# Expert rows multiplied by their gates in the jobs and added to x in memory by accumulating row stores, with row gathers issued ahead of row stores

## The chip, the cores and the metric

One NeuronCore of one Trainium2 chip runs the whole program. The metric is the device time of one execution in microseconds (us).

## What is computed

A macaron block on x of shape 8 x 512 x 256, which is T = 4096 tokens of D = 256 numbers in fp32: a feed-forward half step, an attention step, and the same feed-forward half step again.

```python
x = x + 0.5 * ffn(layernorm(x))
x = x + attention(layernorm(x))       # gated linear attention, 4 heads, chunks of 64
x = x + 0.5 * ffn(layernorm(x))       # the same weights again

# ffn, E = 8 experts of H = 512, TOP_K = 2
probs = softmax(flat @ router_w + router_b)
weights = zeros.at[token, topk_idx].add(topk_probs)
shared = gelu(flat @ sw1 + sb1) @ sw2 + sb2
expert = gelu(flat @ rw1[e] + rb1[e]) @ rw2[e] + rb2[e]
out = shared + sum over e of expert * weights[:, e]
```

## The kernel before

x stays in SBUF as `k.x`, 32 tiles of 128 tokens; a group is four tiles (512 tokens), and there are G = 8 groups. Matmul operands are split in a high and a low part, so each product is three matmuls.

**One ffn.** First all groups are normalised, turned and routed; the normalised rows go to memory (`xn_rows`, 1 KB a token, line 402). Then TensorE runs the shared expert over the eight groups (`first(group(g))`, `second(g)`), while VectorE writes out a chain of small operations between the groups' work (`shared(g)`: `base`, `low`, `add`): it counts tokens per expert, gives each of the 8192 pairs of token and expert a slot, and makes the tables `job_expert`, `pair_gate` (lines 770 to 780), `slot_outs` (which row of memory a slot's result goes to) and `slot_tokens` (which token a slot reads, line 792). `tokens_ready` releases the gathers.

**The jobs.** 23 jobs follow in a cycle of three: full, full, half (512, 512 and 256 slots of one expert). GpSimd gathers a job's rows with one indirect DMA for each 128 slots into `rows_in` (`gather`, line 371). TensorE's order for job j is `job_first(j)`, `turn(j + 1)` (transposes, line 892), `job_second(j - 1)` (line 873). VectorE's is `w1_low(j + 2)`, `job_low(j + 1)`, `low(j)`, `w2_low(j + 1)`, `take(j - 1)`; `take` (line 596) adds the bias to the sums in PSUM and writes `rows_out`, after a wait that the stores of the job before have landed, since `rows_out` is there once. The next `job_second` waits for `take` to have emptied PSUM (`out_taken`). GpSimd then stores the rows to `slot_y` in memory, one indirect DMA for each 128 rows (`store`, line 379); each pair has its own row there, 2 x 4096 rows in all. Its queue is written out by hand: the gathers of four jobs, and then

```python
            for n in range(JOBS):
                store(Job(0, n))
                if n + CYCLE + 1 < JOBS:
                    gather(Job(0, n + CYCLE + 1))     # CYCLE = 3
```

**After the jobs.** The rows in `slot_y` are multiplied by their gates and added to `k.x` elsewhere. After the first ffn this is done by attention (`add_outputs`, line 1223): 1 MB of `slot_y` for each of the eight sequences b is loaded and added in eight VectorE operations. Those of sequences 0 and 1 stand ahead of attention's loop, those of b + 2 inside the slots c = 1 to 3 of sequence b (in slots of the last two sequences there are none). After the second ffn `combine` does it: eight loads of 1 MB (line 966), 64 VectorE operations (line 996) and eight stores to the output (line 981).

Of the kernel before, what the change touches and what calls it, by code (L numbers as in the profile page):

```python
# [14 lines left out]
P = 128  # L15
F32 = mybir.dt.float32
F32R = mybir.dt.float32r
BF16 = mybir.dt.bfloat16
U32 = mybir.dt.uint32
# [4 lines left out]
T = 4096  # L24
D = 256
# [10 lines left out]
SLOTS = GN  # L36

# [81 lines left out]
def constants(nc, k, dram):  # L119

    with ExitStack() as ctx:
# [30 lines left out]
        def _(pool):  # L152
            pool.memset(k.ident[:, :], 0.0).then_inc(zeroed, 1)
            pool.memset(k.neg_half[:, :], -0.5).then_inc(zeroed, 1)
            pool.iota(k.spare_rows[:, :], pattern=[[0, -(-COLS // GT)], [P, GT]], base=TOP * T + 1, channel_multiplier=1,
# [91 lines left out]
def ffn(nc, k, dram, w, name):  # L247
# [9 lines left out]
    with ExitStack() as ctx:  # L257
# [14 lines left out]
        rows_in = [sb("rows_in0", [P, GT, D])]  # L272
        rows_out = sb("rows_out", [P, GT, D])
        rows_in += [sb(f"rows_in{at}", [P, GT // 2 if at == CYCLE - 1 else GT, D]) for at in range(1, CYCLE)]
# [7 lines left out]
        pair_int = sb("pair_int", [P, COLS], U32)  # L282
# [47 lines left out]
        rows_stored, based = sem("rows_stored"), sem("based")  # L330
        b2_loaded = [sem(f"b2_loaded{at}") for at in range(CYCLE)]
# [15 lines left out]
        xn_groups = dram["xn_rows"].rearrange("(g t p) d -> g p t d", t=GT, p=P)  # L347

        @block.gpsimd
        def _(pool):  # L350
# [15 lines left out]
            def gather(j):  # L366

                if j.number >= CYCLE:
                    wait_apart(pool, k, turned, j.number - CYCLE + 1)
                for t in range(j.tiles):  # L370
                    pool.indirect_dma_start(rows_in[j.at][:, t, :], None, dram["xn_rows"],  # L371
                                            bass.IndirectOffsetOnAxis(ap=k.slot_tokens[:, j.cols + t:j.cols + t + 1], axis=0)
                                            ).then_inc(rows_loaded[j.at], 16)

            def store(j):

                for t in range(j.tiles):
                    wait_apart(pool, k, out_taken, GT * (G + j.number) + GT // j.tiles * (2 * (t // 2) + 2))
                    pool.indirect_dma_start(dram["slot_y"],  # L379
                                            bass.IndirectOffsetOnAxis(ap=k.slot_outs[:, j.cols + t:j.cols + t + 1], axis=0),  # L380
                                            rows_out[:, t, :], None).then_inc(rows_stored, 16)

            pool.wait_ge(tokens_ready, 1)
            for p in range(2):
                wait_apart(pool, k, kept[p], 16 * (G // 2))
            for n in range(CYCLE + 1):
                gather(Job(0, n))
            for n in range(JOBS):
                store(Job(0, n))
                if n + CYCLE + 1 < JOBS:  # L390
                    gather(Job(0, n + CYCLE + 1))
            pool.wait_ge(rows_stored, 16 * Job(0, JOBS).tiles_before)

        @block.sync
        def _(sp):
# [26 lines left out]

            sp.wait_ge(tables_ready, 1)
# [104 lines left out]
        def _(dve):  # L528
# [213 lines left out]
            shared(4)  # L742
            def owners(out, numbers, ends):
# [26 lines left out]
            dve.wait_ge(exp_out, 1)  # L770
            link(dve.tensor_reduce(total[:, :], probs[:, :, :], AX_X, ALU.add))
            link(dve.reciprocal(total[:, :], total[:, :]))
            link(dve.tensor_tensor(probs[:, :, :], probs[:, :, :], total[:, :].unsqueeze(2).to_broadcast([P, TILES, E]),
                                   ALU.mult))
            dve.wait_ge(chosen_done, 1)
            link(dve.scalar_tensor_tensor(out=k.gate[:, :, :], in0=probs[:, :, :], scalar=0.5, in1=chosen[:, :, :],
                                          op0=ALU.mult, op1=ALU.mult))
            dve.tensor_tensor(picked[:, 0, :, :], k.gate[:, :, :], best[:, :, :], ALU.mult)
            link(dve.tensor_tensor(picked[:, 1, :, :], k.gate[:, :, :], next_best[:, :, :], ALU.mult))
            link(dve.tensor_reduce(k.pair_gate[:, :, :], picked[:, :, :, :], AX_X, ALU.add))  # L780
# [7 lines left out]
            dve.scalar_tensor_tensor(out=spare[:, :], in0=pair_row[:, :], scalar=-1.0, in1=spare[:, :], op0=ALU.add, op1=ALU.add)  # L788
            link(dve.tensor_scalar(pair_row[:, :], pair_row[:, :], -1.0, 0.0, ALU.add, ALU.max))
            dve.tensor_copy(k.slot_outs[:, :], spare[:, :])  # L790
            link(dve.tensor_copy(pair_int[:, :], pair_row[:, :]))
            dve.tensor_scalar(k.slot_tokens[:, :], pair_int[:, :], 1, None, ALU.logical_shift_right).then_inc(tokens_ready, 1)
            base(G - 2)
# [154 lines left out]
def combine(nc, k, dram, name, stores):  # L948

    R = 4  # L950
    with ExitStack() as ctx:  # L951
        got = ctx.enter_context(nc.sbuf_tensor(f"{name}_got", [P, R, GT, TOP, D], F32))
        got_in = [nc.alloc_semaphore(f"{name}_got_in{r}") for r in range(R)]
        added = nc.alloc_semaphore(f"{name}_added")
        half_added = nc.alloc_semaphore(f"{name}_half_added")
        stored = nc.alloc_semaphore(f"{name}_stored")
        block = ctx.enter_context(nc.Block())
        y_rows = dram["slot_y"][0:TOP * T].rearrange("(g t p a) d -> g p t a d", t=GT, p=P, a=TOP)
        out_rows = dram["out"].rearrange("b n d -> (b n) d").rearrange("(g t p) d -> g p t d", t=GT, p=P)

        @block.sync
        def _(sp):
            def load(g, r, reuse):
                if reuse:
                    sp.wait_ge(added, GT * (g - R + 1))
                sp.dma_start(got[:, r, :, :, :], y_rows[bass.ds(g, 1)].rearrange("o p t a d -> p (o t) a d")  # L966
                             ).then_inc(got_in[r], 16)

            for r in range(R):
                load(r, r, False)  # L970
            with sp.Fori(1, G // R) as q:
                for r in range(R):
                    load(R * q + r, r, True)

        @block.scalar
        def _(act):
            if not stores:
                return
            with act.Fori(0, G) as g:
                act.wait_ge(added, GT * (g + 1))  # L980
                act.dma_start(out_rows[bass.ds(g, 1)].rearrange("o p t d -> p (o t) d"), k.x[:, bass.ds(GT * g, GT), :]
                              ).then_inc(stored, 16)
            act.wait_ge(stored, 16 * G)

        @block.vector
        def _(dve):
            with dve.Fori(0, G // R) as q:  # L987
                for r in range(R):
                    g = R * q + r
                    dve.wait_ge(got_in[r], 16 * (q + 1))  # L990
                    for a, done in ((0, half_added), (1, added)):
                        for t in range(GT):
                            if a:
                                dve.wait_ge(half_added, GT * g + t + 1)  # L994
                            xt = k.x[:, GT * g + t, :]
                            dve.scalar_tensor_tensor(out=xt, in0=got[:, r, t, a, :],  # L996
                                                     scalar=k.pair_gate[:, a, bass.ds(GT * g + t, 1)],
                                                     in1=xt, op0=ALU.mult, op1=ALU.add).then_inc(done, 1)


def attention(nc, k, dram):
# [9 lines left out]
    with ExitStack() as ctx:  # L1011
# [18 lines left out]
        expert_out = sb("expert_out", [P, GT, TOP, D])  # L1030
# [49 lines left out]
        expert_out_in, first_added, both_added = sem("expert_out_in"), sem("first_added"), sem("both_added")  # L1080
# [50 lines left out]
        def _(sp):  # L1131
            y_rows = dram["slot_y"][0:TOP * T].rearrange("(g t p a) d -> g p t a d", t=GT, p=P, a=TOP)

            def load_outputs(b, reuse):
                if reuse:
                    sp.wait_ge(both_added, b)
                sp.dma_start(expert_out[:, :, :, :], y_rows[bass.ds(b, 1)].rearrange("o p t a d -> p (o t) a d")
                             ).then_inc(expert_out_in, 16)

            load_outputs(0, False)  # L1140
# [7 lines left out]
            with sp.Fori(1, B) as b:  # L1148
                load_outputs(b, True)
# [64 lines left out]
        def _(dve):  # L1214
            def add_outputs(b, part):

                dve.wait_ge(expert_out_in, 16 * b + 16)
                pairs = [(a, t) for a in range(TOP) for t in range(GT)]
                for a, t in pairs[part]:
                    if (a, t) == (1, 0):  # L1220
                        dve.wait_ge(first_added, b + 1)
                    xt = k.x[:, GT * b + t, :]
# [563 lines left out]
```

## Time and profile before

| what | us |
|---|---|
| median of 3 runs | 1385.01 (1384.3 to 1387.13) |
| the profiled execution, its own time | 1383.98 |
| its span, first to last instruction | 1382.2 |
| jobs of the first ffn, from the first turn to the last row store | 160 to 455 |
| attention, from its first load | 462 |
| jobs of the second ffn, to the last row store | 1045 to 1338 |
| combine, from its first load to the end | 1345 to 1382 |

The profile gives, for each engine, when its instructions ran and what ended the idle time before them. PE is TensorE, DVE is VectorE, ACT is ScalarE, POOL is GpSimd, SPq the queue of DMAs that SyncE issues. The terms of the change are differences of such times.

### The profile page before, as it was taken

What the parts mean: (1) busy time and instruction counts of PE and PEld (TensorE: products, weight loads), DVE (VectorE), ACT (ScalarE), POOL (GpSimd) and SP (SyncE); (2) the same over time, 40 slices, a digit from 0 to 9 for tenths busy, and PEclk for the clock granted to TensorE, in tenths of its full rate; (3) what the DMA queues carried; (4) which work ended last, traced back from release to release, by engine and by line L of the source; (5) the groups of instructions that cost most, each with busy time, mean ns of one, the idle gap of its engine ahead of it and who ended that gap; (6) DMA issues with size and microseconds to landing.
All of it is one profiled execution on the core that took longest, in us unless ns stands there. A gap on an engine that the chain in (4) does not pass through costs nothing. (4 is left out here: it accounts for less than half of the span.)

```text
span 1382.2 us, 22312 instructions
## 1 busy us (share of the span) xinstructions
PE 1149.1 (83%) x7009; PEld 1031.8 (75%) x7009; DVE 933.5 (68%) x1847; ACT 681.3 (49%) x1124; POOL 517.0 (37%) x530
## 2 busy tenths in 40 slices
PE   4899799998997089889988998699997999989840
PEld 4798688888886078777777777597986888878840
DVE  5799555555553387987887786677894555555527
ACT  3444366666563146455555555244444666656510
POOL 3200436666553342333233333230003566656530
PEclk9699899999998589999999999857998999999975
DMA  6100235555452300000000000030003455555429
GB/s 217 61 1 16 88 132 171 179 181 183 162 172 84 137 31 32 31 0 30 30 8 23 1 1 1 30 107 16 1 16 122 164 179 178 178 156 191 140 72 350
DMA packets 88136, 133.90 MB, mean 97 GB/s; under 512 B 9060, under 2 KB 57096, under 8 KB 88072
## 3 DMA queue, kind: packets, MB, share of 16 engines
q1 hardware_dynamic: 68256, 87.84, 19.0%
q0 software_dynamic: 14976, 40.91, 9.3%
q10 hardware_dynamic: 4840, 4.36, 0.9%
q8 instruction: 33, 0.54, 0.2%
q14 instruction: 31, 0.25, 0.1%
HBM read 100.05 MB, written 33.03 MB: 96 GB/s over the span
## 5 line engine op out<-in xcount | busy, mean ns | idle before, releaser
L873 PE MATMUL ffn_out_ps<-ffn_w_hi,ffn_h_hi 128*128 128x256 f32 x880 | 261.5, 297 | 7.8 <-DVE ffn_w_lo L243 7.7
L371 POOL DMA_INDIRECT ffn_rows_in<-xn_rows,slot_tokens x156 | 165.1, 1058 | 247.7 <-issue 246.8
L873 PE MATMUL ffn_out_ps<-ffn_w_lo,ffn_h_hi 128*128 128x256 f32 x880 | 256.7, 292 | 0.0
L873 PE MATMUL ffn_out_ps<-ffn_w_hi,ffn_h_lo 128*128 128x256 f32 x880 | 256.3, 291 | 0.0
L379 POOL DMA_INDIRECT slot_y<-ffn_rows_out,slot_outs x156 | 169.1, 1084 | 225.0 <-DVE ffn_rows_out L596 187.2
L491 ACT ACTIVATE ffn_h_hi<-ffn_h 128x512 fp32r<-128x512 f32 (+1 forms) x248 | 143.9, 584 | 140.8 <-PE ffn_out_ps L873 139.1
L565 DVE TENSOR_TENSOR ffn_h_lo<-ffn_h,ffn_h_hi 128x512 fp32r<-128x512 f32 (+1 forms) x248 | 151.1, 629 | 80.3 <-ACT ffn_h_hi L491 78.7
L873 PEld LDWEIGHTS ffn_out_ps<-ffn_w_hi,ffn_h_hi 128*128 128x128 f32 x880 | 177.7, 202 | 10.3 <-DVE ffn_w_lo L243 8.7
L873 PEld LDWEIGHTS ffn_out_ps<-ffn_w_lo,ffn_h_hi 128*128 128x128 f32 x880 | 177.3, 201 | 0.6
L873 PEld LDWEIGHTS ffn_out_ps<-ffn_w_hi,ffn_h_lo 128*128 128x128 f32 x880 | 176.7, 201 | 0.0
L482 ACT ACTIVATE ffn_h<-ffn_hid_ps,job_b 128x512 f32<-128x512 f32 (+1 forms) x184 | 112.1, 621 | 77.7 <-PE ffn_hid_ps L860 64.0
L860 PE MATMUL ffn_hid_ps<-ffn_jobT_hi,ffn_w_hi 128*128 128x512 f32 (+1 forms) x368 | 133.3, 362 | 5.0 <-issue 5.0
L238 DVE TENSOR_TENSOR ffn_w_lo<-ffn_w_in,ffn_w_hi 128x1024 fp32r<-128x1024 f32 x46 | 56.4, 1225 | 119.0 <-ACT ffn_w_hi L230 119.0
L860 PE MATMUL ffn_hid_ps<-ffn_jobT_lo,ffn_w_hi 128*128 128x512 f32 (+1 forms) x368 | 132.9, 361 | 0.0
L860 PE MATMUL ffn_hid_ps<-ffn_jobT_hi,ffn_w_lo 128*128 128x512 f32 (+1 forms) x368 | 132.5, 360 | 0.0
L1184 POOL TENSOR_SCALAR attn_o_mean<-attn_o_sum 128x4 f32<-128x4 f32 x32 | 14.6, 456 | 235.0 <-DVE attn_o_sum L1354 235.0
L892 PE MATMUL ffn_turn_ps<-ident,ffn_rows_in 128*128 128x128 f32 x312 | 51.4, 313 | 53.5 <-DMA ffn_rows_in<-xn_rows,slot_tokens 53.4
L892 PEld LDWEIGHTS ffn_turn_ps<-ident,ffn_rows_in 128*128 128x128 f32 x312 | 41.4, 160 | 62.6 <-DMA ffn_rows_in<-xn_rows,slot_tokens 59.4
L571 DVE TENSOR_TENSOR ffn_jobT_lo<-ffn_turn_ps,ffn_jobT_hi 128x1024 fp32r<-128x1024 f32 (+1 forms) x46 | 48.6, 1057 | 51.6 <-ACT ffn_jobT_hi L497 51.6
L860 PEld LDWEIGHTS ffn_hid_ps<-ffn_jobT_hi,ffn_w_hi 128*128 128x128 f32 x368 | 70.6, 192 | 15.1 <-issue 5.7
L860 PEld LDWEIGHTS ffn_hid_ps<-ffn_jobT_hi,ffn_w_lo 128*128 128x128 f32 x368 | 70.3, 191 | 10.5
L860 PEld LDWEIGHTS ffn_hid_ps<-ffn_jobT_lo,ffn_w_hi 128*128 128x128 f32 x368 | 70.5, 192 | 9.1
(285 smaller groups left out, 2694.3 us busy)
## 6 DMA issues: line engine op xcount, KB each, us to landing
ffn_w_in<-in_rw SPq DMA_DIRECT2D x92, 512.0 KB, 3.5
xn_rows<-ffn_early SPq DMA_DIRECT2D x16, 512.0 KB, 2.9
attn_expert_out<-slot_y SPq DMA_DIRECT2D x8, 1024.0 KB, 5.6
ffn_combine_got<-slot_y SPq DMA_DIRECT2D x8, 1024.0 KB, 9.8
ffn_b_in<-in_rb SPq DMA_DIRECT2D x46, 128.0 KB, 3.7
x<-in_x SPq DMA_DIRECT2D x4, 1024.0 KB, 6.8
out_x<-x ACTq DMA_DIRECT2D x8, 512.0 KB, 9.2
ffn_rows_in<-xn_rows,slot_tokens POOLq DMA_INDIRECT x156, 3.6
```

Source lines behind the costliest of these rows:

```text
L238: dve.tensor_tensor(self.w1_lo[:, :, :], self.w1_in[:, :, :], self.w1_hi[:, :, :].bitcast(F32), ALU.subtract).then_inc(self.w1_split, 1)
L371: pool.indirect_dma_start(rows_in[j.at][:, t, :], None, dram["xn_rows"], bass.IndirectOffsetOnAxis(ap=k.slot_tokens[:, j.cols + t:j.cols + ...
L379: pool.indirect_dma_start(dram["slot_y"], bass.IndirectOffsetOnAxis(ap=k.slot_outs[:, j.cols + t:j.cols + t + 1], axis=0), rows_out[:, t, ...
L482: act.activation(h32[:, c, 0:width], hid_ps[:, c % HB, 0:width], ACT.Gelu, bias=bias(c)).then_inc(gelu_done, 1)
L491: act.activation(h_hi[:, c, 0:width], h32[:, c, 0:width], ACT.Copy).then_inc(h_hi_done, 1)
L565: dve.tensor_tensor(h_lo[:, c, 0:width], h32[:, c, 0:width], h_hi[:, c, 0:width].bitcast(F32), ALU.subtract).then_inc(h_split, 1)
L571: dve.tensor_tensor(jobT_lo[:, :, 0:width], turn_ps[:, :, 0:width], jobT_hi[:, :, 0:width].bitcast(F32), ALU.subtract).then_inc(job_split, 1)
L860: last = pe.matmul(hid_ps[:, c % HB, 0:width], w1[:, kd, c * P:(c + 1) * P], x, start=(n == 0), stop=(n == len(passes) - 1))
L873: last = pe.matmul(out_ps[:, t // 2, (t % 2) * D:(t % 2 + 1) * D], h[:, c, t * P:(t + 1) * P], w2[:, c, :], start=(c == 0 and n == 0 and t ...
L892: last = pe.transpose(turn_ps[:, kd, t * P:(t + 1) * P], rows_in[j.at][:, t, kd * P:(kd + 1) * P], k.ident[:, :])
L1184: pool.tensor_scalar(o_mean[:, :], o_sum[:, :], 1.0 / DV, EPS, ALU.mult, ALU.add).then_inc(mean_done, 1)
```

## The change

- A row of `xn_rows` and of `rows_in` becomes 258 numbers long: the 256 of the normalised token and its two gates. The gates are worked out earlier in VectorE's chain (after group 4 in place of after group 5's and the last chunk of slots) and written to the last two columns by one DMA of SyncE (`gate_rows`); the first gather waits for it.
- A new tensor `sums` in memory has a row for each token. GpSimd writes x there, one plain DMA a group, as soon as the shared expert is added to it (`begin`).
- In each job VectorE picks each slot's gate from the gathered row (`pick`, two small operations), and `take` multiplies the rows in `rows_out` by it (two operations for a full job, one for a half).
- `store` adds the rows to `sums` with an accumulating indirect DMA. A job's stores wait on GpSimd until those of the job before have landed.
- GpSimd's order becomes gather(n + 4), then store(n).
- `add_outputs` and `combine` go. Attention loads x from `sums`, 512 KB for each sequence; after the second ffn four DMAs copy `sums` to the output, memory to memory.

```diff
             def gather(j):
                 if j.number >= CYCLE:
+                    pool.wait_ge(gates_picked, j.number - CYCLE + 1)
                     wait_apart(pool, k, turned, j.number - CYCLE + 1)
...
+            def begin(g):
+                pool.wait_ge(out_taken, GT * (g + 1))
+                pool.dma_start(sum_groups[g], k.x[:, GT * g:GT * (g + 1), :]).then_inc(begun, 16)
+
             def store(j):
+                if j.number == 0:
+                    wait_apart(pool, k, tokens_ready, 2)
+                    wait_apart(pool, k, begun, 16 * G)
+                else:
+                    wait_apart(pool, k, rows_stored, 16 * j.tiles_before)
                 for t in range(j.tiles):
-                    wait_apart(pool, k, out_taken, GT * (G + j.number) + GT // j.tiles * (2 * (t // 2) + 2))
-                    pool.indirect_dma_start(dram["slot_y"],
+                    wait_apart(pool, k, rows_ready, GT * j.number + GT // j.tiles * (2 * (t // 2) + 2))
+                    pool.indirect_dma_start(dram["sums"],
                                             bass.IndirectOffsetOnAxis(ap=k.slot_outs[:, j.cols + t:j.cols + t + 1], axis=0),
-                                            rows_out[:, t, :], None).then_inc(rows_stored, 16)
+                                            rows_out[:, t, :], None, compute_op=ALU.add).then_inc(rows_stored, 16)
+            for g in range(G - 2):
+                begin(g)
             pool.wait_ge(tokens_ready, 1)
             for p in range(2):
                 wait_apart(pool, k, kept[p], 16 * (G // 2))
+            wait_apart(pool, k, gates_kept, 16)
             for n in range(CYCLE + 1):
                 gather(Job(0, n))
+            for g in range(G - 2, G):
+                begin(g)
             for n in range(JOBS):
-                store(Job(0, n))
                 if n + CYCLE + 1 < JOBS:
                     gather(Job(0, n + CYCLE + 1))
+                store(Job(0, n))
...
+            sp.wait_ge(gates_made, 1)
+            sp.dma_start(gate_rows, pair_gate[:, :, :]).then_inc(gates_kept, 16)
             sp.wait_ge(tables_ready, 1)
...
             def take(j, reuse):
                 dve.wait_ge(b2_loaded[j.at], 16 * j.cycle + 16)
                 if reuse:
                     wait_apart(dve, k, rows_stored, 16 * j.tiles_before)
+                dve.wait_ge(gates_picked, j.number + 1)
                 n, share = j.tiles, GT // j.tiles
                 for a in range(n // 2):
...
+                for a in range(n // 2):
+                    dve.wait_ge(out_taken, GT * (G + j.number) + share * (2 * a + 2))
+                    pair = rows_out[:, 2 * a:2 * a + 2, :]
+                    dve.tensor_tensor(pair, pair, job_gate[j.at][:, 2 * a:2 * a + 2].unsqueeze(2).to_broadcast([P, 2, D]),
+                                      ALU.mult).then_inc(rows_ready, 2 * share)
+
+            def pick(j):
+                dve.wait_ge(rows_loaded[j.at], 16 * j.tiles_at + 16 * j.tiles)
+                dve.tensor_tensor(side_gate[j.at][:, 0:j.tiles, :], rows_in[j.at][:, 0:j.tiles, D:ROW],
+                                  slot_side[:, bass.ds(j.cols, j.tiles), :], ALU.mult).then_inc(gates_masked, 1)
+                dve.wait_ge(gates_masked, j.number + 1)
+                dve.tensor_reduce(job_gate[j.at][:, 0:j.tiles], side_gate[j.at][:, 0:j.tiles, :], AX_X, ALU.add
+                                  ).then_inc(gates_picked, 1)
...
             dve.tensor_scalar(k.slot_tokens[:, :], pair_int[:, :], 1, None, ALU.logical_shift_right).then_inc(tokens_ready, 1)
...
+            dve.tensor_copy(k.slot_outs[:, :], spare[:, :]).then_inc(tokens_ready, 1)
+            pick(Job(0, 0))
             base(G - 2)
             w.w1_low(dve, 1)
             low(G - 1)
...
             def job(j):
                 w.w1_low(dve, j.number + 2)
                 job_low(j.ahead(1))
+                pick(j.ahead(1))
                 low(G + j.number, j.width)
...
-def combine(nc, k, dram, name, stores):
+def finish(nc, k, dram):
...
+        sums = dram["sums"][0:T].rearrange("(q p r) d -> q p (r d)", q=4, p=P)
+        out = dram["out"].rearrange("b n d -> (b n) d").rearrange("(q p r) d -> q p (r d)", q=4, p=P)
         @block.sync
         def _(sp):
+            for q in (0, 2):
+                sp.dma_start(out[q], sums[q]).then_inc(stored, 16)
+            sp.wait_ge(stored, 32)
...
         @block.scalar
         def _(act):
+            for q in (1, 3):
+                act.dma_start(out[q], sums[q]).then_inc(also_stored, 16)
+            act.wait_ge(also_stored, 32)
...
-            load_outputs(0, False)
+            sum_groups = dram["sums"][0:T].rearrange("(g t p) d -> g p t d", t=GT, p=P)
+            def load(b):
+                if b:
+                    sp.wait_ge(x_loaded, 16 * b)
+                sp.dma_start(k.x[:, GT * b:GT * (b + 1), :], sum_groups[b]).then_inc(x_loaded, 16)
+            load(0)
...
-                if c and more > 1:
-                    add_outputs(b + 2, (slice(0, 3), slice(3, 6), slice(6, 8))[c - 1])
...
-            add_outputs(0, slice(0, 8))
             statistics(0)
...
-            add_outputs(1, slice(0, 8))
             dve.wait_ge(const_ready, 2)
```

## Rows read from the trace of the kernel before

**Rows 1.** Whole span, the page: busy time and share of TensorE, instructions.
```profile
PE 1149.1 (83%) x7009; PEld 1031.8 (75%) x7009; DVE 933.5 (68%) x1847; ACT 681.3 (49%) x1124; POOL 517.0 (37%) x530
```

**Rows 2.** Whole span, waits: engine, line, releaser, us in total, times, longest.
```profile
PE ffn_turn_ps L892 <- DMA ffn_rows_in<-xn_rows,slot_tokens: 53.4, 17, 5.7
```

**Rows 3.** Windows of one job cycle each: us, busy, PEclk, DMA, GB/s; first ffn.
```profile
288.10:321.20 33.10, 30.95 (x214) 28.45 (x213) 19.91 (x26) 21.83 (x37) 21.64 (x21) 1.00 0.57 186
...
sum 212.50, PE 193.69 PEld 178.95 DVE 120.79 ACT 131.40 POOL 125.04; mean PE 32.28 PEld 29.82 DVE 20.13 ACT 21.90 POOL 20.84
```

**Rows 4.** Six windows of one job cycle each, second ffn: their sum.
```profile
sum 212.30, PE 193.29 PEld 178.47 DVE 120.66 ACT 131.47 POOL 125.71; mean PE 32.22 PEld 29.75 DVE 20.11 ACT 21.91 POOL 20.95
```

**Rows 5.** Timeline of one cycle, first ffn: start us, us, instruction, idle before.
```profile
265.28 1.00 POOL L379 DMA_INDIRECT slot_y<-ffn_rows_out,slot_outs  x1 [3.61 <-DVE ffn_rows_out L596]
...
270.55 0.99 POOL L371 DMA_INDIRECT ffn_rows_in<-xn_rows,slot_tokens  x1 [0.30 <-issue]
...
273.23 1.28 DVE L596 TENSOR_TENSOR ffn_rows_out<-ffn_out_ps,ffn_b_in 128x512 f32<-128x512 f32 x2
274.44 0.95 POOL L371 DMA_INDIRECT ffn_rows_in<-xn_rows,slot_tokens  x1 [0.30 <-issue]
...
278.27 1.97 PE L892 MATMUL ffn_turn_ps<-ident,ffn_rows_in 128*128 128x128 f32 x8 [2.23 <-DMA ffn_rows_in<-xn_rows,slot_tokens]
```

**Rows 6.** All gathers of line 371: issue to landing.
```profile
DMA to landing us min/median/max: 2.6/3.6/7.1
```

**Rows 7.** Timeline, start of the first ffn's jobs.
```profile
149.94 0.20 DVE L792 TENSOR_SCALAR slot_tokens<-ffn_pair_int 128x78 uint32<-128x78 uint32 x1
...
151.19 1.22 DVE L238 TENSOR_TENSOR ffn_w_lo<-ffn_w_in,ffn_w_hi 128x1024 fp32r<-128x1024 f32 x1
151.25 2.25 POOL L371 DMA_INDIRECT ffn_rows_in<-xn_rows,slot_tokens  x1 [100.40 <-issue]
...
160.45 1.97 PE L892 MATMUL ffn_turn_ps<-ident,ffn_rows_in 128*128 128x128 f32 x8 [5.37 <-DMA ffn_rows_in<-xn_rows,slot_tokens]
...
164.90 0.77 PE L860 MATMUL ffn_hid_ps<-ffn_jobT_hi,ffn_w_hi 128*128 128x512 f32 x1 [2.48 <-issue]
```

**Rows 8.** Timeline, first ffn: first operation of the tables, and the gates in VectorE's chain.
```profile
118.51 0.17 DVE L749 TENSOR_TENSOR ffn_single_number<-is_full,ffn_end 128x23 f32<-128x23 f32 x1
...
140.42 0.41 DVE L771 TENSOR_REDUCE ffn_total<-ffn_early 128x32 f32<-128x256 f32 x1
...
142.97 0.69 DVE L780 TENSOR_REDUCE pair_gate<-ffn_early 128x64 f32<-128x512 f32 x1
```

**Rows 9.** DMA issues: KB each, us to landing.
```profile
attn_wgk<-in_Wgk SPq DMA_DIRECT2D x1, 4.0 KB, 6.8
```

**Rows 10.** Timeline, end of the second ffn's jobs and start of combine.
```profile
1325.15 0.39 PE L873 MATMUL ffn_out_ps<-ffn_w_hi,ffn_h_hi 128*128 128x256 f32 x1 [3.83 <-DVE ffn_w_lo L243]
...
1337.39 0.97 POOL L379 DMA_INDIRECT slot_y<-ffn_rows_out,slot_outs  x1 [0.30 <-issue]
1344.69 19.14 SPq L966 DMA_DIRECT2D ffn_combine_got<-slot_y  x8
```

**Rows 11.** Window of combine: columns as in rows 3.
```profile
1344.70:1382.20 37.50, 0.00 (x0) 0.00 (x0) 25.69 (x64) 0.00 (x0) 0.00 (x0) 0.50 0.91 336
```

**Rows 12.** Timeline, VectorE at attention's start.
```profile
467.66 3.38 DVE L1223 SCALAR_TENSOR_TENSOR x<-attn_expert_out,pair_gate,x 128x256 f32<-128x256 f32 x8 [17.67 <-DMA attn_expert_out<-slot_y]
...
474.73 5.57 DVE L1245 TENSOR_SCALAR attn_xn<-x,attn_mean_var,attn_rstd 128x256 f32<-128x256 f32 x4 [1.61 <-POOL attn_rstd L1168]
...
486.39 6.27 DVE L1223 SCALAR_TENSOR_TENSOR x<-attn_expert_out,pair_gate,x 128x256 f32<-128x256 f32 x8
```

**Rows 13.** Timeline, the split that ends sequences 5, 6 and 7's preparation.
```profile
731.84 0.70 DVE L1253 CAST attn_xT_hi<-attn_xT 128x1024 fp32r<-128x1024 f32 x1 [0.95 <-ACT attn_xT L1449]
...
781.42 0.69 DVE L1253 CAST attn_xT_hi<-attn_xT 128x1024 fp32r<-128x1024 f32 x1 [0.96 <-ACT attn_xT L1449]
...
829.99 0.69 DVE L1253 CAST attn_xT_hi<-attn_xT 128x1024 fp32r<-128x1024 f32 x1 [0.97 <-ACT attn_xT L1449]
```

More of the change, by code:

```diff
@@ L281, in ffn @@
         pair_row, spare = sb("pair_row", [P, COLS]), sb("spare", [P, COLS])
-        pair_int = sb("pair_int", [P, COLS], U32)
+        pair_int, side_int = sb("pair_int", [P, COLS], U32), sb("side_int", [P, COLS], U32)
+        token = sb("token", [P, COLS])
+        slot_side = sb("slot_side", [P, COLS, TOP])
+        pair_gate = sb("pair_gate", [P, TILES, TOP])
+        side_gate = [sb(f"side_gate{at}", [P, GT, TOP]) for at in range(CYCLE)]
+        job_gate = [sb(f"job_gate{at}", [P, GT]) for at in range(CYCLE)]
         HB = 4
@@ L742, in _ @@
             shared(4)
+            dve.wait_ge(exp_out, 1)
+            link(dve.tensor_reduce(total[:, :], probs[:, :, :], AX_X, ALU.add))
+            link(dve.reciprocal(total[:, :], total[:, :]))
+            link(dve.tensor_tensor(probs[:, :, :], probs[:, :, :], total[:, :].unsqueeze(2).to_broadcast([P, TILES, E]),
+                                   ALU.mult))
+            dve.wait_ge(chosen_done, 1)
+            link(dve.scalar_tensor_tensor(out=k.gate[:, :, :], in0=probs[:, :, :], scalar=0.5, in1=chosen[:, :, :],
+                                          op0=ALU.mult, op1=ALU.mult))
+            dve.tensor_tensor(picked[:, 0, :, :], k.gate[:, :, :], best[:, :, :], ALU.mult)
+            link(dve.tensor_tensor(picked[:, 1, :, :], k.gate[:, :, :], next_best[:, :, :], ALU.mult))
+            dve.tensor_reduce(pair_gate[:, :, :].rearrange("p t a -> p a t"), picked[:, :, :, :], AX_X, ALU.add
+                              ).then_inc(gates_made, 1)
             def owners(out, numbers, ends):
@@ L769, in _ @@
             name_slots(3)
[L770 to L780, printed above, removed]
             shared(6)
@@ L945, in _ @@
             job_second(Job(0, JOBS - 1))
-def combine(nc, k, dram, name, stores):
-    R = 4
+def finish(nc, k, dram):
     with ExitStack() as ctx:
[L952 to L956, printed above, removed]
+        stored = ctx.enter_context(nc.semaphore("sums_stored"))
+        also_stored = ctx.enter_context(nc.semaphore("sums_also_stored"))
@@ L975, in _ @@
         @block.scalar
         def _(act):
[L977 to L998, printed above, removed]
+            for q in (1, 3):
+                act.dma_start(out[q], sums[q]).then_inc(also_stored, 16)
@@ L1147, in _ @@
             sp.dma_start(bgk[:, :], dram["bgk"].rearrange("(o h) -> o h", o=1).to_broadcast([P, NH])).then_inc(loaded, 16)
-            with sp.Fori(1, B) as b:
-                load_outputs(b, True)
+            for b in range(1, B):
+                load(b)
             sp.wait_ge(loaded, 64)
@@ L1214, in _ @@
         def _(dve):
[L1215 to L1222, printed above, removed]
-                    last = dve.scalar_tensor_tensor(out=xt, in0=expert_out[:, t, a, :], scalar=k.pair_gate[:, a, bass.ds(GT * b + t, 1)],
-                                                    in1=xt, op0=ALU.mult, op1=ALU.add)
-                    if (a, t) in ((0, GT - 1), (1, GT - 1)):
-                        last.then_inc((first_added, both_added)[a], 1)
             def statistics(b):
-                wait_apart(dve, k, both_added, b + 1)
+                wait_apart(dve, k, x_loaded, 16 * b + 16)
                 for t in range(GT):
@@ L1755, in macaron @@
                 if part == parts[-1]:
-                    combine(nc, k, dram, f"{part}_combine", True)
+                    finish(nc, k, dram)
         if parts[-1] == "attn":
```

48 lines of the change are left out of this document (19 added, 29 removed).

## The prediction

> **What bounds the kernel now.** I read the page first: TensorE is busy 83% of the span [rows 1], so what it waits for comes next. The view of waits names one wait that the change touches: transposes of gathered rows (line 892), 53.4 us in 17 waits [rows 2]. Then windows of one job cycle each (full, full, half), cut at the half job's first store. The best cycle of the first ffn took 33.1 us with TensorE busy 30.95 us at the full clock; six cycles took 212.5 us in the first ffn and 212.3 in the second [rows 3, 4], so 35.4 a cycle. The reader should see that the same work needs 31.0 us on TensorE and that even the best cycle has a wait in it.
>
> The timeline shows why. GpSimd spends about 1.30 us from one indirect DMA to the next: gathers start at 270.55 and, three later, at 274.44 [rows 5]. It starts the four stores of a job at 265.28, and only behind them the gathers, whose rows TensorE takes at 278.27 after waiting 2.23 us [rows 5]. So in these stages the gather ends last, because it stands behind a store in a queue written by hand. Outside the jobs three stretches have TensorE still: the first gather (5.37 us idle, [rows 7]), attention's start, and combine, 37.5 us with no matmul [rows 11].
>
> The sums below are made against the profiled execution, 1383.98 us (span 1382.2 and 1.8 around it); it is 1.0 us below the median of the runs, which I add back at the end.
>
> **A. Gathers ahead of stores.** gather(n + 4) now goes out behind store(n - 1), a whole job (6 to 13 us) earlier. What it waits for itself is early enough: job n + 1 is turned, and picked, before `take(n - 1)` in VectorE's order, hence before store(n - 1). The largest wait in the rows is 5.7 us [rows 2], so a gather that starts a job earlier is no longer late. What is late next is either TensorE itself (31.0 us a cycle) or the loop of stores: `take` adds (two operations of 0.64 us [rows 5]), then multiplies (two more), the store is issued, its rows land, and only then may the next `take` and the next store go. With pitch p from one indirect store to the next and landing time L of the last, the loop is for a full job 2.3 + 3p + L (two adds, one multiply, 0.4 of waits; the second multiply lies under the first stores) and for a half job 1.7 + p + L. A cycle is thus 6.3 + 7p + 3L. GpSimd alone needs 10p + 10 x 1.3 a cycle.
>
> Neither p nor L of an accumulating store is in this trace. Bounds for p: below 1.30, the plain one [rows 5]; above 2.6, twice that, an estimate for a row that must be read as well as written. Bounds for L: below 2.6, the fastest gather [rows 6]; above 7.3, what lies between the last plain store's issue and the next stage's first load [rows 10]. I take p = 1.4 and L = 4.5: the nearest row is the plain indirect DMA with the same 128 rows (1.30; gathers land in 3.6 us in the median), and one further read of memory comes on top. The loop is 6.3 + 9.8 + 13.5 = 29.6 and GpSimd 27.0, both under 31.0. The legs are uneven and VectorE has two multiplies and the pick (two operations of about 0.2 [rows 7, 8] and a wait: 0.5) more for each full job, so I put the cycle at 32.0: 3.4 us less, in 12 cycles, **-41 us**. VectorE's 20.1 us of work a cycle [rows 3] becomes about 25, still below 32; that cover is what makes the multiplies cost nothing here.
>
> **B. Start of the jobs, twice.** `tokens_ready` stays at 150.1 [rows 7]. Ahead of the gathers in GpSimd's queue now stands `begin(5)`, released by the same addition that precedes the tables; a plain DMA from GpSimd isn't in the trace: below it costs nothing, above 4 us (its 512 rows at an indirect DMA's 128 a us); I take 1. Then `pick(Job 0)` stands in VectorE's order ahead of `base`, `w1_low`, `low` and waits for the first gather. Before, all three ran while the rows were on their way, and rows landed to first product took 164.90 - 160.45 = 4.45 us [rows 7]. Now behind the landing come pick 0.5, `base` and `w1_low` 1.2 each [rows 7], four `low` at 0.64, and `job_low` at 1.2: 6.7. So 2.3 + 1 is lost, say **+3.5 each, +7**. `begin(6)` and `begin(7)` stand ahead of gather(4), which has three jobs of time. The gates' DMA (4096 pieces of 8 bytes) starts after the gates' 3.2 us [rows 8], which now stand at 118.5, and has until 151.25: 29 us. Small pieces: 4 KB in 256 pieces landed in 6.8 us [rows 9], which bounds it between 6.8 and, if all of that were the pieces, 16 x 6.8 = 109 us. I take 15, hidden under the slots' tables.
>
> **C. End of the jobs, twice.** `w2_low` of the last job stands behind `take(21)`'s two new multiplies, and TensorE waits for exactly it, 3.83 us now [rows 10]: +1.3. The last rows are multiplied too: +1.4. The last stores wait for those of job 21 to land (about +1), and land later themselves (+0.9, from 3.6 to 4.5). **+4.5 each, +9.**
>
> **D. Combine becomes a copy.** 37.5 us [rows 11] go. The copy moves 4.19 MB. Below: at combine's 336 GB/s [rows 11] with each byte counted once, 12.5 us and the fastest landing's 2.6 [rows 6], 15. Above: each byte crosses memory twice, and combine's rate counts its reads and writes together: 25 and 2.6, 27.6. Both ends are the same row read in two ways; I take 22, a little nearer to the upper, which counts as the row does: **-15.5**. At the lower end the sum would be 1323. The Trainium skill (DMA: Bandwidth & Descriptors, "Latency and other measured facts") gives 214 GB/s per direction for copies between tensors in memory; by it, an estimate from that page, the copy is 19.6 us and the sum about 1330. No copy of this kind is in the trace of before.
>
> **E. Attention.** Its eight additions for sequence 0 go (3.38 us, on the path to the first statistics [rows 12]). The load is half as large (about -1). `scale` took 5.57 us while GpSimd split weights; four operations of its size take 1.7 by the additions' 0.42 each [rows 12]. It now runs before that split: about -4, or 0 if another operation meets the split instead. The second eight (6.27 us [rows 12]) stand ahead of the first gate logits: -2 of it, since TensorE had other products. In the loop I don't have to guess: from split to split sequence 5, with additions, takes 781.42 - 731.84 = 49.58 us and sequence 6, without, 829.99 - 781.42 = 48.57 [rows 13]. So each of six sequences gives 1.0 though it loses 8 x 0.42 = 3.4 us of VectorE's work. Start 8 to 10 (range 4 to 11), loop 6: **-14**.
>
> **The sum.** -41 + 7 + 9 - 15.5 - 14 = -54.5: 1329.5 for the profiled execution, about **1330** as a median. That the rows written in the first part lie 1032 bytes apart, and that the shared expert's part gains a few small operations while it loses two ahead of `tokens_ready`, I cost at nothing: the former is waited for two groups later, the latter lie in VectorE's wait for the first gather.
>
> **Rivals.**
> *The stores become the late part, but below today's cycle.* With p = 1.7 and L = 5.5 the loop is 6.3 + 11.9 + 16.5 = 34.7 a cycle; A gives 0.7 x 12 = 8, and the rest -13.5: 1384 - 21.9 + 1.0 = 1363. For it: loop and TensorE are only 1.4 us apart by my own numbers. Against: half jobs leave time to catch up.
> *The stores are slow, and the kernel is slower than before.* It decides from a cycle of 35.4 + 13.5/12 = 36.5, that is 7p + 3L = 30.2. With p doubled to 2.6 GpSimd alone needs 39.0 a cycle: +43 - 13.5, about 1415. For it: memory must be read before each sum is written, and nothing in this trace shows it done fast. Against: a plain store's row is one of many in flight, and the DMA share of a cycle is 0.57 [rows 3].
> *The gates' store is late.* If its pieces took 60 us it would end at 182 and each ffn would lose 30: 1390; 109 us gives 1490. The Trainium skill (DMA: Bandwidth & Descriptors, "Specifications") says that pieces under 512 bytes are read, changed and written back, which speaks for slow ones; the 6.8 us of [rows 9] neither shows nor excludes it.
> *The order does nothing*, because a store that waits for its predecessor to land holds the gather behind it: A is 0, 1371. Against it, the gather stands a whole job further ahead.
>
> **Chances and range.** Forecast (1300 to 1348) 0.62; stores late but below today's cycle (1348 to 1385) 0.20; slow stores 0.12; late gates 0.04; no effect of the order 0.02. The range is 1300 to 1385: it leaves out the slower cases (0.16) and little below, since all of A (TensorE's 31.0, -53), B and C at half (-8) and the copy's lower bound (-7) together, about 1303, is nearly its lower end. Faster by over 0.2% (what a measurement of this kernel can tell from no change) 0.82, within it 0.03, slower 0.15.
>
> **What the next profile would show.** Right: line 892's wait falls from 53.4 us to the two first gathers (about 15), a cycle is 31 to 33 us at clock 1.00, the end behind the last store is a copy of 15 to 27 us, split to split 48.6 in attention. Wrong: TensorE waits at line 873 for `take`, `take` for stores to land, or GpSimd's indirect stores take 2 us and more.

## The result and the profile after

The changed kernel takes 1458.74 us (median of 4 runs, 1457.45 to 1466.37) against 1385.47 before: a ratio of 1.0539 (95% interval 1.0502 to 1.0577), slower by some 73 us where 1330 was forecast. Its profiled execution has a span of 1455.7 us.

The page's first part, and its row for GpSimd's queue of DMAs (packets, MB, share of the 16 engines' time):

```profile
PE 1181.0 (81%) x7009; PEld 1060.9 (73%) x7009; DVE 937.6 (64%) x1897; ACT 681.1 (47%) x1124; POOL 634.1 (44%) x546
...
q0 software_dynamic: 32256, 49.46, 18.5%
```

TensorE runs the same 7009 matmuls as in [rows 1] and is busy 32 us longer with them; GpSimd is busy 117 us longer than the 517.0 us it had. Windows of one job cycle each, first ffn, and the sum of five:

```profile
265.00:307.50 42.50, 34.92 (x219) 32.17 (x219) 23.84 (x38) 21.97 (x36) 28.82 (x20) 0.90 0.62 145
...
sum 209.80, PE 171.55 PEld 158.03 DVE 117.70 ACT 108.18 POOL 137.05; mean PE 34.31 PEld 31.61 DVE 23.54 ACT 21.64 POOL 27.41
```

A cycle takes 42.0 us against 35.4 in [rows 3], and 42.5 in the second ffn (212.4 us for five). Stage by stage, the two ffns' jobs take 308.0 and 314.8 us from the first row store to the last, against 260.2 and 259.1: 103.5 us more, of which twelve cycles at 6.6 to 7.1 us are some 80. The first stores come 2.4 and 3.0 us later in their ffn, attention gives back 14.1 and the copy 21.3. Together that is 73.5 us, the difference of the two spans, so the loss arises in the jobs. The view of waits says where:

```profile
POOL sums L401 <- DVE ffn_rows_out L631: 164.7, 45, 7.7
DVE ffn_rows_out L626 <- DMA sums<-ffn_rows_out,slot_outs: 162.8, 28, 7.9
...
PE ffn_out_ps L925 <- DVE ffn_rows_out L626: 103.4, 26, 5.6
```

The wait for gathered rows in [rows 2] is no longer among the large ones. In its place stands a ring: `take`'s adds (line 626) wait 162.8 us for stores to land, the stores wait 164.7 us for `take`'s multiplies (line 631), and TensorE's `job_second` (line 925) waits 103.4 us for `take` to empty PSUM. One turn of it in the timeline, a full job and then the start of a half one:

```profile
289.64 1.29 DVE L626 TENSOR_TENSOR ffn_rows_out<-ffn_out_ps,ffn_b_in 128x512 f32<-128x512 f32 x2 [6.59 <-DMA sums<-ffn_rows_out,slot_outs]
...
290.85 1.28 DVE L631 TENSOR_TENSOR ffn_rows_out<-ffn_rows_out,ffn_job_gate 128x512 f32<-128x512 f32 x2
...
290.98 0.58 PE L925 MATMUL ffn_out_ps<-ffn_w_hi,ffn_h_hi 128*128 128x256 f32 x1 [4.31 <-DVE ffn_rows_out L626]
...
292.35 2.41 POOL L401 DMA_INDIRECT sums<-ffn_rows_out,slot_outs  x1 [5.13 <-DVE ffn_rows_out L631]
...
293.07 0.41 PE L925 MATMUL ffn_out_ps<-ffn_w_hi,ffn_h_hi 128*128 128x256 f32 x1
...
295.06 1.70 POOL L401 DMA_INDIRECT sums<-ffn_rows_out,slot_outs  x1 [0.30 <-issue]
...
297.07 1.55 POOL L401 DMA_INDIRECT sums<-ffn_rows_out,slot_outs  x1 [0.30 <-issue]
298.92 1.92 POOL L401 DMA_INDIRECT sums<-ffn_rows_out,slot_outs  x1 [0.30 <-issue]
...
305.23 0.69 DVE L626 TENSOR_TENSOR ffn_rows_out<-ffn_out_ps,ffn_b_in 128x512 f32<-128x512 f32 x1 [5.81 <-DMA sums<-ffn_rows_out,slot_outs]
...
307.54 1.81 POOL L401 DMA_INDIRECT sums<-ffn_rows_out,slot_outs  x1 [1.60 <-DVE ffn_rows_out L631]
...
309.66 1.58 POOL L401 DMA_INDIRECT sums<-ffn_rows_out,slot_outs  x1 [0.31 <-issue]
```

Read the starts: `take` at 289.64, its first store 2.71 us later, four stores in 6.57 us (2.19 from one to the next, where plain indirect DMAs went out every 1.30 [rows 5]), and 6.31 us from the last store's start to the next `take`. That is 15.6 us for a full job, whose share of TensorE's 31 us a cycle, by its slots (512 of 1280), is about 12.4.

Outside the jobs: start of the jobs, attention's start and two of its splits, the last job, and the copy.

```profile
151.28 0.20 DVE L835 TENSOR_SCALAR slot_tokens<-ffn_pair_int 128x78 uint32<-128x78 uint32 x1
...
152.67 1.07 POOL L383 DMA_INDIRECT ffn_rows_in<-xn_rows,slot_tokens  x1 [1.66 <-DVE slot_outs L842]
...
516.22 1.41 DVE L1237 BATCH_NORM_STATS2 attn_stats<-x 128x6 f32<-128x256 f32 x4 [18.45 <-DMA x<-sums]
...
519.78 1.38 DVE L1251 TENSOR_SCALAR attn_xn<-x,attn_mean_var,attn_rstd 128x256 f32<-128x256 f32 x4 [1.63 <-POOL attn_rstd L1187]
...
524.62 4.13 DVE L1259 CAST attn_xT_hi<-attn_xT 128x1024 fp32r<-128x1024 f32 x1 [2.33 <-ACT attn_xT L1451]
...
817.53 0.69 DVE L1259 CAST attn_xT_hi<-attn_xT 128x1024 fp32r<-128x1024 f32 x1 [0.96 <-ACT attn_xT L1451]
...
866.10 0.69 DVE L1259 CAST attn_xT_hi<-attn_xT 128x1024 fp32r<-128x1024 f32 x1 [0.95 <-ACT attn_xT L1451]
...
1414.09 0.58 PE L925 MATMUL ffn_out_ps<-ffn_w_hi,ffn_h_hi 128*128 128x256 f32 x1 [5.04 <-DVE ffn_w_lo L244]
...
1432.22 1.55 POOL L401 DMA_INDIRECT sums<-ffn_rows_out,slot_outs  x1 [0.30 <-issue]
1439.51 1.24 SPq L1012 DMA_DIRECT2D out_x<-sums  x2
```

The window of the copy (columns as in [rows 3]), to set beside combine's 37.50 us [rows 11]:

```profile
1439.50:1455.70 16.20, 0.00 (x0) 0.00 (x0) 0.00 (x0) 0.00 (x0) 0.00 (x0) 0.50 0.78 259
```

### The profile page after: what moved, and what is told of

Same layout as the page of the kernel before. It is cut to its first block and busy times, and to the rows that moved or that the text cites. A ratio compares the mean times of both kernels' runs of the same rounds, so it can differ in the third digit from the quotient of the medians.

```text
span 1455.7 us, 22367 instructions
## 1 busy us (share of the span) xinstructions
PE 1181.0 (81%) x7009; PEld 1060.9 (73%) x7009; DVE 937.6 (64%) x1897; ACT 681.1 (47%) x1124; POOL 634.1 (44%) x546
## 3 DMA queue, kind: packets, MB, share of 16 engines
q0 software_dynamic: 32256, 49.46, 18.5%
## 5 line engine op out<-in xcount | busy, mean ns | idle before, releaser
L925 PE MATMUL ffn_out_ps<-ffn_w_hi,ffn_h_hi 128*128 128x256 f32 x880 | 275.9, 314 | 116.0 <-DVE ffn_rows_out L626 103.4
L401 POOL DMA_INDIRECT sums<-ffn_rows_out,slot_outs x156 | 280.8, 1800 | 198.5 <-DVE ffn_rows_out L631 164.7
L925 PEld LDWEIGHTS ffn_out_ps<-ffn_w_hi,ffn_h_hi 128*128 128x128 f32 x880 | 189.2, 215 | 125.6 <-DVE ffn_rows_out L626 76.2
L925 PE MATMUL ffn_out_ps<-ffn_w_lo,ffn_h_hi 128*128 128x256 f32 x880 | 269.8, 307 | 0.0
L925 PE MATMUL ffn_out_ps<-ffn_w_hi,ffn_h_lo 128*128 128x256 f32 x880 | 269.2, 306 | 0.0
L925 PEld LDWEIGHTS ffn_out_ps<-ffn_w_lo,ffn_h_hi 128*128 128x128 f32 x880 | 190.6, 217 | 0.5
L925 PEld LDWEIGHTS ffn_out_ps<-ffn_w_hi,ffn_h_lo 128*128 128x128 f32 x880 | 189.4, 215 | 0.0
L626 DVE TENSOR_TENSOR ffn_rows_out<-ffn_out_ps,ffn_b_in 128x512 f32<-128x512 f32 x78 | 50.8, 685 | 181.7 <-DMA sums<-ffn_rows_out,slot_outs 162.8
L1203 POOL TENSOR_SCALAR attn_o_mean<-attn_o_sum 128x4 f32<-128x4 f32 x32 | 14.6, 456 | 231.9 <-DVE attn_o_sum L1360 231.9
L390 POOL DMA_DIRECT2D sums<-x x16 | 12.8, 798 | 213.7 <-DVE x L614 213.7
L511 ACT ACTIVATE ffn_h<-ffn_hid_ps,b 128x512 f32<-128x512 f32 x64 | 43.6, 690 | 65.9 <-PE ffn_hid_ps L912 58.9
```

What stands on the lines that cost most here:

```text
L390: pool.dma_start(sum_groups[g], k.x[:, GT * g:GT * (g + 1), :]).then_inc(begun, 16)
L401: pool.indirect_dma_start(dram["sums"], bass.IndirectOffsetOnAxis(ap=k.slot_outs[:, j.cols + t:j.cols + t + 1], axis=0), rows_out[:, t, :] ...
L511: act.activation(h32[:, c, 0:width], hid_ps[:, c % HB, 0:width], ACT.Gelu, bias=bias(c)).then_inc(gelu_done, 1)
L925: last = pe.matmul(out_ps[:, t // 2, (t % 2) * D:(t % 2 + 1) * D], h[:, c, t * P:(t + 1) * P], w2[:, c, :], start=(c == 0 and n == 0 and t ...
L1203: pool.tensor_scalar(o_mean[:, :], o_sum[:, :], 1.0 / DV, EPS, ALU.mult, ALU.add).then_inc(mean_done, 1)
```

## Experiments

Theory A: the accumulating store is slower than a plain one (about 2.2 us from one to the next, and 5.8 to 7.0 us from a job's last store to the `take` that waits for its landing, by kind of job), and with one `rows_out` buffer that closes a loop of `take`, stores and landing which is longer than TensorE's work. The rivals are named with each run, and each ratio is to the kernel before as it ran beside that run (1377.86 or 1376.46 us).

**Plain stores.** The stores overwrite; so the additions to x are left out of the output.

```diff
-  rows_out[:, t, :], None, compute_op=ALU.add).then_inc(rows_stored, 16)
+  rows_out[:, t, :], None).then_inc(rows_stored, 16)
```

> The changed kernel with plain row stores to the same rows in place of accumulating ones; the additions are left out. Theory A (the accumulating store's own issue time and landing, in a loop through the single buffer of outgoing rows, set the job cycle of 42 us): stores issue every 1.3 us and land 3 us after the last, the loop falls under TensorE's 31, a cycle takes 31 to 33 us and the kernel 1325 to 1350. Theory B (the multiplies, picks and added waits make the loop slow, whatever the store): a cycle stays over 38 us and the kernel over 1410.

Measured: 1310.52 us, ratio 0.9513 (0.9495 to 0.9532), below even the range expected. Five cycles of the first ffn:

```profile
255.00:415.00 160.00, 152.29 (x1048) 140.08 (x1048) 117.58 (x185) 105.49 (x177) 112.98 (x94) 1.00 0.60 186
```

And `take`'s wait for landing, 162.8 us in the changed kernel:

```profile
DVE ffn_rows_out L626 <- DMA sums<-ffn_rows_out,slot_outs: 16.0, 19, 3.4
```

A cycle is 32.0 us, the size that step A gave it, at the full clock, with multiplies, picks and all waits in place, so theory B falls. One keyword is worth 0.10 of the time before, some 142 us. Everything else of the change together makes the kernel faster. The queue's packets fall from 32,256 to 17,280 at the same 49.46 MB: the additions account for the other 14,976.

**The order alone.** The kernel before, with only the gather put ahead of the store.

```diff
             for n in range(JOBS):
-                store(Job(0, n))
                 if n + CYCLE + 1 < JOBS:
                     gather(Job(0, n + CYCLE + 1))
+                store(Job(0, n))
```

> The kernel before, with gather(n + 4) ahead of store(n) as the only edit. Theory A: the wait for gathered rows at the transposes falls from 53 us to the two first gathers, a cycle from 35.4 to 31 to 32.5 us, the kernel to 1335 to 1350. Rival (the stores are then late instead, or the transfers collide): waits for the buffer of outgoing rows take its place, and the time stays at 1370 to 1390.

Measured: 1331.99 us, ratio 0.9675 (0.9653 to 0.9696), a little better than expected.

```profile
246.80:403.20 156.40, 153.22 (x1058) 141.63 (x1057) 98.80 (x130) 106.75 (x180) 102.65 (x95) 1.00 0.63 189
```

31.3 us a cycle with TensorE busy 30.6: there is next to nothing left to wait for. The wait for gathered rows, 53.4 us in [rows 2], is left to the two first gathers, as the prediction said:

```profile
PE ffn_turn_ps L892 <- DMA ffn_rows_in<-xn_rows,slot_tokens: 9.2, 2, 5.3
```

Of the versions here that leave no work out it is the fastest, ahead of both kernels.

**The old order in the changed kernel.** The same two lines swapped back.

```diff
             for n in range(JOBS):
+                store(Job(0, n))
                 if n + CYCLE + 1 < JOBS:
                     gather(Job(0, n + CYCLE + 1))
-                store(Job(0, n))
```

> The changed kernel with store(n) ahead of gather(n + 4), as before the change. Theory A: the stores are paced by their own landing, so they start no earlier without gathers in front of them; the gathers are later but a cycle is 42 us long: 1450 to 1490. Theory C (gathers in front of the stores on GpSimd's queue delay the stores and make the loop long): faster than the changed kernel, under 1435.

Measured: 1468.24 us, ratio 1.0655 (1.0628 to 1.0682). Set against 1.0539, the order is worth 0.012 of the time before, 16 us, where it was worth 0.033 on its own. With the old order TensorE waits for gathered rows again:

```profile
PE ffn_turn_ps L944 <- DMA ffn_rows_in<-xn_rows,slot_tokens: 115.0, 29, 8.6
```

Its wait for `take` (103.4 us) is no longer among the large ones, and `take` waits 87.1 us for landing in place of 162.8. So the gathers stand in the loop too when they are issued behind slow stores; the order changes which wait TensorE meets, and the time little. That the slow stores are behind both is argued from these waits and not shown by a run of its own.

**Three buffers.** `rows_out` three times (two of them in memory that `lane_is` no longer needs); `take` waits for the job two before in place of the last one. A job's stores still wait for those of the job before to land.

```diff
-  wait_apart(dve, k, rows_stored, 16 * j.tiles_before)
+  wait_apart(dve, k, rows_stored, 16 * j.ahead(-1).tiles_before)
...
-  rows_out[:, t, :], None, compute_op=ALU.add).then_inc(rows_stored, 16)
+  rows_out[j.at][:, t, :], None, compute_op=ALU.add).then_inc(rows_stored, 16)
```

> The changed kernel with a buffer of outgoing rows for each of the three jobs of a cycle, so that the additions of a job's bias wait for the stores of the job two before, not one; the stores of a job still wait for the landing of those of the job before. Theory A: additions, multiplies and TensorE leave the loop, which keeps 3 pitches and a landing for a full job (13 us) and one and a landing for a half (6.5): a cycle of 33 to 37 us, the kernel 1350 to 1395. Rival (the wait between the stores on GpSimd paces the loop as it is, and the buffer hides nothing): 1440 and more.

Measured: 1349.70 us, ratio 0.9796 (0.9775 to 0.9817): of the 0.10 that accumulating costs, 0.074 (103 us) was the one buffer. Five cycles:

```profile
258.30:430.80 172.50, 157.39 (x1047) 145.10 (x1045) 116.11 (x182) 106.46 (x178) 132.05 (x94) 0.96 0.76 170
```

34.5 us a cycle. GpSimd is busy 132.05 us in 94 instructions, and with the 0.30 us that stand ahead of each indirect DMA that is 160 of the 172.5: the queue that issues is nearly full, and most of what is left are its waits for landing (35.4 us in 11 waits, in both ffns).

**Two sums.** The version with three buffers, and jobs of odd number add to a second tensor, so that a store waits for the job two before (and `take` for the job three before). What the second tensor holds is left out of the output.

```diff
-  wait_apart(pool, k, rows_stored, 16 * j.tiles_before)
+  back = Job(0, j.number - 2)
+  wait_apart(pool, k, rows_stored[back.at], 16 * (back.tiles_at + back.tiles))
...
-  pool.indirect_dma_start(dram["sums"],
+  pool.indirect_dma_start(dram["sums2" if j.number % 2 else "sums"],
```

> The version with three rows_out buffers, and jobs of odd number adding to a second tensor, so that a store waits for the job two before in place of the one before (what the second tensor holds is left out of the output). Theory A: GpSimd's queue is the bound with three buffers, and its waits for landing were 35 us of it in 11 waits; without them a cycle is GpSimd's issues alone, 10 x 1.9 + 10 x 1.3 = 32 us, in all 1318 to 1338 us. Rival: the issues already fill GpSimd and the waits lay beside other work, 1343 to 1352 us.

Measured: 1337.74 us, ratio 0.9733 (0.9696 to 0.9771), at the upper end of theory A's range.

```profile
257.90:422.20 164.30, 151.99 (x1014) 140.04 (x1013) 113.58 (x178) 103.34 (x173) 135.66 (x95) 0.97 0.78 176
...
257.90:292.30 34.40, 32.47 (x227) 29.89 (x225) 26.16 (x41) 24.09 (x42) 28.33 (x20) 1.00 0.77 181
...
395.40:422.20 26.80, 25.35 (x170) 22.96 (x169) 19.52 (x30) 17.82 (x30) 22.48 (x15) 1.00 0.81 158
```

GpSimd's 135.66 and 95 times 0.30 are 164.2 of 164.3 us: it issues without a pause. The mean of 32.9 us a cycle is low because the last window has few gathers left (15 instructions in 26.80 us); the four before it take 34.4 in the mean, against 31 that TensorE needs. So even without any wait for landing these stores hold the jobs above what TensorE needs.

**Accumulating into own rows.** The version with the order alone, accumulating into `slot_y`, where each pair has a row of its own; the rows start from x, so the output has x too many times. No multiplies, and no wait of a store for the one before.

```diff
+            def begin(g):
+                pool.wait_ge(out_taken, GT * (g + 1))
+                for a in range(TOP):
+                    pool.dma_start(y_groups[a, g], k.x[:, GT * g:GT * (g + 1), :]).then_inc(begun, 16)
...
-  rows_out[:, t, :], None).then_inc(rows_stored, 16)
+  rows_out[:, t, :], None, compute_op=ALU.add).then_inc(rows_stored, 16)
```

> The kernel before with gathers ahead of stores, and its row stores accumulating into slot_y, where each pair has a row of its own (they start from x in place of nothing, so the output has x too many times). No multiplies in the jobs, and no wait of a store for the one before it. Theory A (the accumulating store itself takes 2 us from one to the next and lands in 5.5 to 6.4 us, and with one rows_out buffer that closes a loop of take, stores, landing): a cycle of 39 to 40 us in place of 31.6, in all 1410 to 1445 us. Rival S (what is slow is adding to rows that another job has just written, and waiting for that job to land): own rows are as quick as plain stores, 1335 to 1350 us.

Measured: 1419.77 us, ratio 1.0301 (1.0249 to 1.0352), inside theory A's range, though the cycle (37.2 us) is below the 39 to 40 I gave it. All its stores, by their line:

```profile
L389 POOL DMA_INDIRECT slot_y<-ffn_rows_out,slot_outs x156: 1552/1612/2520, 196.1 to 1377.0; - x156
...
DMA to landing us min/median/max: 3.7/4.2/6.7
```

and those of the changed kernel:

```profile
L401 POOL DMA_INDIRECT sums<-ffn_rows_out,slot_outs x156: 1551/1694/2630, 196.1 to 1432.2; - x156
...
DMA to landing us min/median/max: 3.5/4.2/7.7
```

The same on rows that nobody else writes: rival S falls. The price belongs to the accumulating store, not to shared rows. The next run says so too: it too has no multiplies, but adds to shared rows and waits from job to job, and its cycle is not longer (36.6 us).

**No multiplies.** The changed kernel without the multiplies by the gates, which the output lacks; a store then waits for `take`'s addition.

```diff
-                for a in range(n // 2):
-                    dve.wait_ge(out_taken, GT * (G + j.number) + share * (2 * a + 2))
-                    pair = rows_out[:, 2 * a:2 * a + 2, :]
-                    dve.tensor_tensor(pair, pair, job_gate[j.at][:, 2 * a:2 * a + 2].unsqueeze(2).to_broadcast([P, 2, D]),
-                                      ALU.mult).then_inc(rows_ready, 2 * share)
```

> The changed kernel without the multiplies by the gates (the output lacks the gates; they are still picked). Theory A: a full job's first store starts 1.2 us earlier in the loop and a half job's 0.6, so a cycle gives back 3 us of 42, in all 1410 to 1435 us. Rival M (VectorE's extra work of 5 us a cycle is the main loss): a cycle of 36 to 37 us, 1375 to 1395 us.

Measured: 1384.17 us, ratio 1.0063 (1.0035 to 1.0091), in rival M's range; theory A's 1410 to 1435 missed.

```profile
257.50:440.60 183.10, 163.58 (x1047) 150.47 (x1047) 103.59 (x160) 107.00 (x177) 134.12 (x94) 0.93 0.71 162
```

36.6 us a cycle: the multiplies cost 5.4 where I had worked out 3. But rival M's own reason, VectorE's load, isn't it: with plain stores the same multiplies stand in a cycle of 32.0 us. They cost because they lie in the loop. From the starts of `take` and stores of jobs 6 to 19 of the first ffn, means added up over a cycle, the changed kernel spends 7.8 us from `take` to the first store, 15.4 between stores and 18.9 from the last store to the next `take`; without multiplies it is 6.2, 14.5 and 16.4 (on own rows, in the run above, 6.4, 14.6 and 16.5). Only the first 1.6 us are the multiplies' own time. Why the other two parts shrink as well, no single row says; that stays open.

## Why the prediction was wrong

**Step A failed, in the values of p and L.** "I take p = 1.4 and L = 4.5: the nearest row is the plain indirect DMA." An accumulating store was no near neighbour of it: by the legs given under the last run p is 2.2 (15.4 / 7) and L is 6.3 (18.9 / 3, up to the next `take`). In the run with plain stores the same legs are 10.7, 10.6 and 11.2, so p is 1.5 and L at most 3.7. The formula named the right chain: 6.3 + 7 x 2.2 + 3 x 6.3 = 40.6, and with 7.8 us from `take` to the first stores in place of 6.3 it is 42.1; measured, 42.0. That the legs add up to a cycle follows from how they are cut; that each is waited for is what the view of waits shows. The cycle was to fall by 3.4 us and rose by 6.6: in twelve cycles 120 us between forecast and result, of 129 in all. Twelve is too few besides: from first to last store an ffn has 22 steps from job to job, 7.3 cycles and not 6. Both values lay between the bounds that I had written (2.6 and 7.3); what was wrong was to take a point near the lower one, and with it to leave the two rivals of this loop only 0.20 and 0.12.

**The rival that it came to** is the second, slow stores, by its own condition: 7p + 3L from 30.2, and it is 34. Its time (1415) and its reason (GpSimd alone at 39 us) are not what happened: GpSimd needed about 33 of the 42 us (27.4 busy and 19 times 0.30), and the loop through one buffer set the cycle. GpSimd's queue stands right behind, as three buffers and two sums show. The signs that the prediction gave for being wrong are the ones that came: TensorE waiting for `take`, `take` for stores to land, stores 2 us and more apart.

**"TensorE itself (31.0 us a cycle)"** was taken at the full clock. In the changed kernel its matmuls are busy 34.3 us a cycle at a granted clock of 0.91, against 30.6 at 1.00 with the order alone. The turn shown above has both of the clock's levels in it, 2.4 GHz (1.00) and 1.2 GHz (0.50). Windows, the first behind the wait of 4.31 us and the second behind the next wait, of 3.26 us:

```profile
290.90:295.00 4.10, 4.02 (x19) 4.02 (x20) 4.07 (x8) 1.26 (x2) 2.41 (x1) 0.50 0.11 19
...
305.90:307.27 1.37, 1.29 (x10) 1.29 (x11) 1.27 (x3) 0.00 (x0) 0.04 (x1) 0.99 0.36 115
307.27:310.60 3.33, 3.33 (x18) 3.33 (x17) 2.06 (x5) 0.74 (x2) 2.75 (x2) 0.50 0.42 147
310.68:314.00 3.32, 3.32 (x29) 3.32 (x29) 1.38 (x2) 1.52 (x3) 2.71 (x3) 1.00 0.84 125
```

At the lower level 19 matmuls take 4.02 us, at the upper one 29 take 3.32. Behind the wait of 4.31 us TensorE ran at the lower level; behind that of 3.26 us it ran at the upper one at first, then at the lower until 310.6. How much of the 42.0 us this adds, and how much is hidden in waits, was not separated.

**"that cover is what makes the multiplies cost nothing here"** held only while TensorE was the bound; in the loop they cost 5.4 us a cycle.

**The order** was right in itself: alone it gives 45.9 us (1331.99 against 1377.86 for the kernel before in the same series), where A promised 41. The fourth rival is thereby wrong for the kernel before, and nearly right for the changed one (16 us).

**B**, the start, +3.5 each: tokens come at 151.28 against 149.94 and the first gather 1.4 us later than in [rows 7]; the first store of the first ffn starts at 196.1 against 193.7 before. +2.4, and +3.0 in the second ffn: a little less. **The gates' store** (4096 pieces of 8 bytes) landed in 6.6 us, so the third rival falls. **C**, +4.5 each: TensorE's wait for `w2_low` grew from 3.83 to 5.04 us as said, but from there to the last store's issue the second ffn took 18.1 us in place of 12.2 [rows 10], again the stores' pitch and landing; from the last store to the next stage it is 7.3 us as before. +7.1.

**D**, -15.5: the copy took 16.2 us, and 21.3 are gained; the lower bound (15) was nearer than my 22. The profile counts a byte of the copy once, 259 GB/s for 4.19 MB, so the row of combine had to be read with each byte counted once. The 214 GB/s per direction of the Trainium skill (DMA: Bandwidth & Descriptors, "Latency and other measured facts") led to an estimate of 19.6 us; the trace shows 16.2, and the measurement decides. By the prediction's own terms 19.6 gives a sum of about 1328, where it says 1330. **E**, -14: attention from its first load to the second ffn's first took 417.2 us against 431.3, -14.1. Split to split it is 866.10 - 817.53 = 48.57, the number that [rows 13] gave for a sequence without additions. `scale` fell from 5.57 to 1.38 us, and the next operation beside GpSimd's split of weights, the cast at 524.62, rose from 0.69 to 4.13, as I had feared; the rest of the start made up for it.

So the parts that could be read from rows came out within a few us, and the one operation that no row showed decided the sign. What it costs even at its best is seen beside the order alone: from first to last store the version with two sums takes 250.7 and 252.4 us in the two ffns, the order alone 234.5 and 233.1. These 35 us are just what the copy and attention give back.

## What to carry to other kernels

An operation that the trace doesn't show deserves the far bound in the sum whenever it stands in a loop through one buffer: here each us of its pitch counted seven times a cycle and each us of its landing three times. Before a plain store is made an accumulating one, see that its source is buffered at least twice and that the queue which issues it has room, and try each part of a bundle alone: two swapped lines held the gain, and one keyword lost three times as much.

## What the runs showed of the hardware

Plain row stores in the kernel before, to set beside the two lines of accumulating ones above:

```profile
L379 POOL DMA_INDIRECT slot_y<-ffn_rows_out,slot_outs x156: 967/990/1764, 193.7 to 1337.4; - x156
```

An accumulating indirect row store of 128 rows of 1 KB keeps GpSimd for 1.55 us at least (median 1.6 to 1.7), where the plain one takes 0.97 at least and 0.99 in the median; from one to the next it is 1.9 to 2.2 us, against 1.30. It lands 4.2 us after its issue in the median and 7.7 at most. From the last store of a job to the `take` that waits for its landing it is 6.3 us in the mean, with plain stores at most 3.7. The same 49.46 MB go as 32,256 packets in place of 17,280. Rows that no other store touches cost the same (median 1.61 us on GpSimd, 4.2 to landing). A copy within memory of 4.19 MB in four slices ran at 259 GB/s, with issue and landing counted.
